# Last stream's weight products of the second and third convolution in fp32r halves, with new orders on all engines

### Which function is being tuned?

```python
def _gcn_layer(x, adj, W, b):
    support = jnp.einsum('bnf,fh->bnh', x, W)
    return jnp.einsum('bnm,bmh->bnh', adj, support) + b
x = jax.nn.relu(_gcn_layer(batch_graph, adj, W1, b1))
x = jax.nn.relu(_gcn_layer(x, adj, W2, b2))
out = _gcn_layer(x, adj, W3, b3)
```

### What does the change do?

Stream 3 joins SUPPORT2_HALVES and SUPPORT3_HALVES, so its four products (two graphs in each of two layers) use `by_nodes` instead of `by_nodes_whole` and wait for `conv1_lo` and `conv2_lo`; these two and `conv1_hi`, `conv2_hi` get a fourth entry. Nearly every other entry of START has a new number too; the core of them:

```diff
--- before.py
+++ after.py
 START = dict(
...
-    gcn_lo=(21.37, 24.99),
-    att_lo=(31.81, 22.98),
-    conv1_w_lo=(28.11, 30.62),
-    conv2_w_lo=(37.37, 40.71),
-    conv3_w_lo=(27.5, 53.22),
-    ah=(50.27, 52.4, 59.99, 56.87, 63.97, 69.26, 65.95, 63.59),
-    conv1=(54.72, 61.71, 71.15, 67.83),
-    conv1_out=(56.37, 63.44, 72.51, 69.27),
-    conv1_hi=(57.23, 64.39, 73.73, None),
-    conv1_lo=(57.7, 65.3, 74.2, None),
-    support2=(58.44, 59.13, 66.29, 67.11, 75.22, 76.3, 70.49, 72.91),
-    support2_out=(60.43, 60.17, 69.01, 68.15, 76.26, 77.34, 76.52, 74.1),
-    conv2=(60.87, 69.6, 78.16, 77.38),
-    conv2_out=(62.15, 70.47, 79.29, 78.14),
-    conv2_hi=(63.26, 71.42, 80.15, None),
-    conv2_lo=(63.69, 72.13, 80.59, None),
-    support3=(64.44, 65.23, 73.46, 74.5, 82.7, 81.62, 79.11, 79.7),
-    support3_out=(None, None, None, None, 83.73, 82.66, None, None),
-    conv3=(75.94, 77.02, 80.58, 81.26, 84.22, 83.42, 82.34, 83.9),
-    residual3=(77.79, 78.13, 82.35, 82.01, 85.05, 84.24, 83.09, 84.61),
-    support3_hi=(67.59, 67.06, 79.03, 76.78, None, None, 80.34, 82.92),
-    support3_lo=(68.01, 71.82, 79.44, 79.75, None, None, 81.28, 83.43),
-    adjT_hi=(64.15, 74.37, None, 46.51),
-    adjT_lo=(68.46, 74.94, None, 76.33),
...
+    gcn_lo=(18.83, 18.14),
+    att_lo=(22.92, 22.22),
+    conv1_w_lo=(30.57, 26.4),
+    conv2_w_lo=(40.65, 50.13),
+    conv3_w_lo=(27.09, 58.93),
+    ah=(52.31, 52.95, 60.01, 58.05, 64.81, 69.29, 65.97, 63.33),
+    conv1=(54.59, 61.67, 70.98, 67.85),
+    conv1_out=(55.8, 63.07, 72.01, 68.89),
+    conv1_hi=(57.15, 64.04, 73.24, 71.11),
+    conv1_lo=(57.61, 64.49, 73.69, 71.57),
+    support2=(59.32, 58.38, 65.23, 66.31, 75.29, 74.57, 73.13, 72.41),
+    support2_out=(60.42, 60.16, 67.72, 67.45, 76.33, 75.61, 74.17, 73.45),
+    conv2=(60.86, 69.63, 76.79, 76.01),
+    conv2_out=(61.86, 70.58, 77.83, 76.77),
+    conv2_hi=(62.85, 72.16, 79.01, 77.72),
+    conv2_lo=(63.29, 72.6, 79.68, 78.4),
+    support3=(64.03, 67.13, 73.85, 77.68, 81.73, 80.65, 79.21, 79.93),
+    support3_out=(None, None, None, None, 82.77, 81.69, None, None),
+    conv3=(70.52, 78.5, 78.86, 81.37, 83.61, 82.81, 82.45, 82.93),
+    residual3=(80.97, 80.63, 80.29, 82.12, 84.43, 83.64, 83.2, 83.99),
+    support3_hi=(65.75, 70.32, 77.57, 78.81, None, None, 81.23, 80.97),
+    support3_lo=(66.95, 70.78, 78.06, 79.35, None, None, 81.65, 82.46),
+    adjT_hi=(64.38, 73.71, None, 39.69),
+    adjT_lo=(68.87, 74.2, None, 69.56),
...
     GCN_HALVES = (0, 1, 2, 3)
     ATT_HALVES = (0, 1, 2, 3)
-    SUPPORT2_HALVES = (0, 1, 2)
-    SUPPORT3_HALVES = (0, 1, 2)
+    SUPPORT2_HALVES = (0, 1, 2, 3)
+    SUPPORT3_HALVES = (0, 1, 2, 3)
```

More of the change, by code:

```diff
@@ L6 @@
 START = dict(
[L7 to L10, removed]
-    gcn_lo=(21.37, 24.99),
-    att_cols=(20.0,),
-    att_hi=(22.0,),
-    att_lo=(31.81, 22.98),
-    conv1_w_hi=(27.04,),
-    conv1_w_lo=(28.11, 30.62),
-    conv2_w_hi=(36.54,),
-    conv2_w_lo=(37.37, 40.71),
-    conv3_w_hi=(25.64,),
-    conv3_w_lo=(27.5, 53.22),
-    bias_less_one=(26.22,),
-    stats0=(3.13, 4.78, 7.93, 7.62, 9.33, 9.02, 12.99, 14.12),
-    variance0=(3.58, 5.4, 8.38, 8.24, 9.78, 9.64, 14.43, 14.57),
@@ L24 @@
[L24 to L85, removed]
-    ah=(50.27, 52.4, 59.99, 56.87, 63.97, 69.26, 65.95, 63.59),
-    ah_out=(53.6, 53.34, 60.74, 59.84, 67.33, 70.03, 66.71, 64.81),
-    ah_lo=(54.24, 53.84, 61.24, 60.93, 68.32, 70.44, 67.2, 65.9),
@@ L100 @@
-    support3_out=(None, None, None, None, 83.73, 82.66, None, None),
-    conv3=(75.94, 77.02, 80.58, 81.26, 84.22, 83.42, 82.34, 83.9),
-    residual3=(77.79, 78.13, 82.35, 82.01, 85.05, 84.24, 83.09, 84.61),
-    store=(177.79, 178.13, 182.35, 182.01, 185.05, 184.24, 183.09, 184.61),
+    keep_warm=(6.53, 8.24, 10.11, 12.28),
+    heads_hi=(10.8,),
+    heads_lo=(11.71,),
+    gcn_hi=(17.44,),
+    gcn_lo=(18.83, 18.14),
+    att_cols=(19.62,),
+    att_hi=(21.5,),
+    att_lo=(22.92, 22.22),
@@ new lines @@
+    conv1_w_hi=(22.03,),
+    conv1_w_lo=(30.57, 26.4),
+    conv2_w_hi=(37.28,),
+    conv2_w_lo=(40.65, 50.13),
+    conv3_w_hi=(26.12,),
+    conv3_w_lo=(27.09, 58.93),
+    bias_less_one=(34.74,),
+    stats0=(3.06, 5.02, 8.75, 9.07, 10.03, 9.72, 12.32, 12.64),
+    variance0=(3.51, 5.47, 9.62, 9.52, 11.3, 11.2, 13.62, 14.31),
+    scale0=(3.77, 5.73),
+    normalise0=(5.57, 6.7, 11.4, 10.88, 12.99, 13.3, 16.26, 16.57),
+    scale0p=(None, 9.88, 11.56, 14.57),
+    transpose0g=(6.03, 7.29),
@@ new lines @@
+    relu0g=(6.52, 7.78),
+    project0g=(7.46, 8.9),
+    project_out=(10.09, 16.73, 18.13, 25.41),
+    transform=(10.96, 17.81, 19.14, 26.44),
+    transform_out=(12.15, 19.01, 21.03, 27.73),
+    to_nodes=(12.8, 22.02, 28.08, 30.31),
+    nodes_out=(13.5, 23.04, 30.36, 32.67),
+    scores=(13.19, 19.69, 24.44, 28.52),
+    mask_scores0=(14.54, 21.85, 27.19, 31.39),
+    tanh0=(15.79, 23.52, 29.41, 33.41),
+    mask_scores1=(17.21, 22.98, 25.79, 29.87),
+    tanh1=(19.48, 24.46, 28.47, 31.23),
@@ new lines @@
+    attend=(20.99, 25.57, 31.01, 34.72),
+    attend_out=(22.55, 26.75, 32.18, 36.07),
+    back=(23.99, 27.64, 33.06, 37.16),
+    residual0=(24.82, 25.16, 28.8, 28.46, 34.23, 33.89, 39.37, 38.05),
+    degrees=(18.99, 18.67, 16.88, 18.34),
+    lap_a=(24.62, 32.63, 23.61, 33.73),
+    adj_mask=(21.65, 39.71, 35.55, 19.32),
+    lap_b=(25.62, 29.89, 15.63, 27.83),
+    lap_c=(28.52, 37.05, 31.26, 38.47),
+    transpose0=(None, 11.86, 14.16, 18.37),
+    relu0=(None, 12.62, 15.02, 20.43),
+    relu0_lo=(None, 13.71, 15.67, 21.06),
@@ new lines @@
+    project=(None, 14.71, 16.41, 22.56),
+    normalise1=(25.5, 26.92, 32.52, 29.47, 35.75, 34.57, 41.65, 39.11),
+    square1=(27.24, 30.83, 34.62, 35.27, 38.57, 40.26, 43.85, 40.66),
+    scale1=(29.09, 31.84, 35.35, 37.62, 39.84, 42.74, 46.29, 41.47),
+    transpose1=(27.09, 32.66, 33.5, 32.84, 36.15, 40.48, 42.81, 40.71),
+    relu1=(28.21, 33.15, 37.02, 35.01, 36.76, 41.06, 45.99, 41.7),
+    relu1_lo=(29.14, 33.56, 37.72, 37.0, 38.39, 44.04, 49.38, 42.22),
+    gcn=(29.61, 34.03, 38.32, 37.61, 39.44, 45.12, 49.87, 43.03),
@@ new lines @@
+    gcn_out=(31.0, 35.16, 40.09, 38.72, 40.87, 46.31, 51.09, 44.56),
+    laplacian=(31.87, 35.69, 41.76, 39.33, 41.64, 46.85, 51.64, 46.07),
+    residual1=(32.78, 36.61, 43.32, 41.26, 42.55, 48.41, 52.81, 47.12),
+    normalise2=(33.3, 37.33, 44.95, 41.96, 43.06, 49.12, 53.53, 48.02),
+    square2=(35.67, 38.18, 46.64, 42.34, 43.45, 49.6, 53.97, 48.46),
+    scale2=(36.26, 39.04, 47.23, 43.54, 44.32, 53.64, 54.56, 52.13),
+    transpose2=(33.72, 39.16, 45.84, 42.64, 43.74, 51.76, 53.94, 49.16),
@@ new lines @@
+    relu2=(34.35, 40.0, 46.38, 43.17, 45.37, 52.79, 54.88, 50.02),
+    relu2_lo=(34.83, 40.48, 46.79, 43.71, 45.98, 54.43, 55.38, 50.48),
+    wh=(36.45, 40.96, 48.2, 44.18, 47.16, 56.72, 56.0, 50.96),
+    wh_out=(37.82, 41.96, 49.24, 45.63, 48.86, 58.15, 57.03, 53.33),
+    spread=(39.04, 42.49, 49.82, 46.18, 49.71, 59.2, 57.57, 53.86),
+    z_out=(39.44, 42.92, 51.02, 47.04, 50.28, 59.64, 57.9, 54.63),
+    logits=(39.91, 44.37, 51.48, 47.51, 50.9, 60.61, 58.3, 55.11),
+    exp=(41.32, 44.98, 51.92, 47.82, 51.53, 61.47, 58.77, 55.42),
@@ new lines @@
+    reciprocal=(41.91, 45.53, 52.44, 48.36, 52.06, 62.0, 59.57, 56.49),
+    normalise_probs=(42.38, 45.76, 53.28, 48.6, 52.92, 62.5, 59.8, 56.72),
+    product=(43.97, 46.62, 54.11, 49.05, 53.37, 63.21, 60.35, 57.62),
+    elu_exp=(44.72, 48.2, 55.14, 51.27, 54.37, 64.68, 61.21, 58.51),
+    elu_relu=(45.21, 48.8, 55.71, 51.69, 54.79, 65.1, 61.63, 58.93),
+    residual2=(45.66, 49.71, 56.16, 52.49, 58.48, 65.56, 62.08, 59.62),
+    stats3=(47.69, 50.16, 56.61, 53.2, 59.25, 66.41, 62.53, 60.07),
@@ new lines @@
+    variance3=(48.28, 50.81, 57.07, 55.29, 59.94, 66.86, 63.19, 60.52),
+    scale3=(48.95, 51.07, 57.33, 55.55, 60.25, 67.12, 63.45, 61.31),
+    normalise3=(50.53, 52.3, 59.15, 57.39, 63.89, 68.26, 65.26, 62.58),
+    residual2_bias=(74.94, 75.63, 65.87, 65.18, 68.18, 70.26, 76.31, 77.0),
+    ah=(52.31, 52.95, 60.01, 58.05, 64.81, 69.29, 65.97, 63.33),
+    ah_out=(53.06, 53.7, 60.77, 59.89, 66.02, 70.05, 66.73, 64.95),
+    ah_lo=(53.79, 54.12, 61.19, 60.79, 67.59, 70.47, 67.28, 66.1),
+    conv1=(54.59, 61.67, 70.98, 67.85),
@@ L104 @@
+    support3_out=(None, None, None, None, 82.77, 81.69, None, None),
+    conv3=(70.52, 78.5, 78.86, 81.37, 83.61, 82.81, 82.45, 82.93),
+    residual3=(80.97, 80.63, 80.29, 82.12, 84.43, 83.64, 83.2, 83.99),
+    store=(180.97, 180.63, 180.29, 182.12, 184.43, 183.64, 183.2, 183.99),
     load_x=(0, 2, 3.5, 5),
```

### Where does the old version spend its time?

How to read it: one execution, slowest core, us unless ns; L and a number is a source line. 1 busy time by engine, 2 the same in 40 slices (tenths; PEclk the granted TensorE clock), 3 DMA queues, 4 the chain that set the end, 5 groups by cost and what they waited for, 6 DMA issues and landing times.

```text
span 90.2 us, 2322 instructions; the slowest of 8 cores (88.7 to 90.2 us)
## 1 busy us (share of the span) xinstructions
PE 83.6 (93%) x798; PEld 75.9 (84%) x798; DVE 69.0 (77%) x214; ACT 65.9 (73%) x180; POOL 54.7 (61%) x130
## 2 busy tenths in 40 slices
PE   5979389999999999999999989999999999999970
PEld 5969278987988877999899978979999999999940
DVE  0244679999968998999999999989999345237680
ACT  6011555399999999996998999999995974377210
POOL 3140574305999897788788869893870960794000
PEclk9999999999999999999999999999999999999999
DMA  1998999950000000000000000000000000003055
GB/s 48 111 232 238 270 272 230 329 184 13 0 7 4 0 11 4 0 0 7 0 0 0 0 0 0 4 0 7 0 0 0 0 11 0 0 0 116 1 176 172
DMA packets 6155, 5.52 MB, mean 61 GB/s; under 512 B 640, under 2 KB 5376, under 8 KB 6144
## 3 DMA queue, kind: packets, MB, share of 16 engines
q1 hardware_dynamic: 6144, 5.38, 22.8%
HBM read 4.33 MB, written 1.05 MB: 60 GB/s over the span
## 4 chain that ended last, share of the span: by engine, by line
PE 52%; DVE 29%; DMA 8%; issue 4%; SPq 2%; ACT 1%; DVEq 0%
PE bank L795 27%; PE score_ps L795 21%; DMA x_in<-x 8%; DVE hT_r_lo L677 4%; DVE scores_sb L692 4%; DVE xn L663 4%; DVE x_res L702 3%; DVE u L712 3%; DVE x_res L718 2%; PE bank L846 2%; DVE x_out L777 1%; ACT scores_sb L534 1%; PE bank L896 1%; DVE probs L727 1%; DVE stats L635 1%
## 5 line engine op out<-in xcount | busy, mean ns | idle before, releaser
L401 POOL TENSOR_TENSOR rstd<-rstd,minus_half 128x1 f32<-128x1 f32 x16 | 9.2, 573 | 1.3
L692 DVE TENSOR_TENSOR scores_sb<-score_ps,adjT 128x1024 f32<-128x1024 f32 x8 | 9.6, 1218 | 0.4 <-issue 0.3
L534 ACT ACTIVATE scores_sb<-scores_sb 128x1024 f32<-128x1024 f32 x8 | 8.3, 1060 | 2.2 <-DVE scores_sb L692 2.1
L630 DVE BATCH_NORM_STATS2 stats<-x_in 128x6 f32<-128x256 f32 x8 | 3.2, 419 | 6.1 <-DMA x_in<-x 6.1
L795 PE MATMUL score_ps<-zeros 128*128 128x128 f32 x36 | 6.7, 346 | 1.0 <-POOL zeros L359 1.0
L795 PEld LDWEIGHTS score_ps<-zeros 128*128 128x128 f32 x36 | 6.2, 259 | 1.0 <-POOL zeros L359 1.0
L500 ACT ACTIVATE squared<-xn 128x256 f32<-128x256 f32 x16 | 6.7, 419 | 0.2 <-DVE xn L663 0.2
L663 DVE TENSOR_SCALAR xn<-x_res,sums 128x256 f32<-128x256 f32 x16 | 5.6, 360 | 0.1
L458 POOL TENSOR_TENSOR x_res<-x_res,b_sb 128x256 f32<-128x256 f32 x8 | 5.6, 730 | 0.0
L412 POOL TENSOR_TENSOR rstd<-rstd,minus_half 128x1 f32<-128x1 f32 x8 | 5.0, 625 | 0.0
L575 ACT ACTIVATE hT<-bank,columns_sb 128x256 f32<-128x256 f32 x8 | 3.8, 472 | 1.6 <-PE bank L795 1.5
(11 more groups left out here) (199 smaller groups left out, 344.0 us busy)
## 6 DMA issues: line engine op xcount, KB each, us to landing
out_x<-x_out SPq DMA_DIRECT2D x8, 128.0 KB, 1.8
x_in<-x SPq DMA_DIRECT2D x3, 256.0 KB, 6.9
W_sb<-w_conv SPq DMA_DIRECT2D x3, 256.0 KB, 6.0
adjT<-adj_t SPq DMA_DIRECT2D x4, 128.0 KB, 6.5
adj_in<-adj SPq DMA_DIRECT2D x4, 128.0 KB, 5.7
x_in<-x SPq DMA_DIRECT2D x2, 128.0 KB, 3.0
Wp_sb<-w_heads SPq DMA_DIRECT2D x1, 256.0 KB, 4.9
Wg_sb<-w_gcn SPq DMA_DIRECT2D x1, 256.0 KB, 5.3
```

The lines of the kernel that those rows point to most:

```text
L401: nc.gpsimd.tensor_tensor(inv_std, inv_std, minus_half[:, 0:1], ALU.pow).then_inc(s_rstd[l], 1)
L534: nc.scalar.activation(t, t, ACT.Tanh).then_inc(s_tanh[i], 1)
L692: nc.vector.tensor_tensor(scores_sb[s % SCORE_BUFFERS][:, part(i, HALF), :].rearrange("p r (c n) -> p (r c) n", n=PN), score_ps[:, part(i, ...
```

### How long did it take before?

| what | value |
|---|---|
| time, median of 3 | 91.35 us |
| profiled execution's own time | 92.01 us |
| its span (slowest core, core 5) | 90.2 us; the cores 88.7 to 90.2 |
| TensorE matmul (PE) | 83.6 us, 93% |
| TensorE weight load (PEld) | 75.9 us, 84% |
| VectorE (DVE) | 69.0 us, 77% |
| ScalarE (ACT) | 65.9 us, 73% |
| GpSimd (POOL) | 54.7 us, 61% |
| chain that ended last | PE 52%, DVE 29%, DMA 8%, issue 4% |

### Faster or slower?

Run time went up by 0.98%.

The changed kernel took 92.23 us (median of 6 executions, 91.78 to 93.65) against 91.35 us for the kernel before (6 executions); the ratio is 1.0098, with a 95% interval of 1.0067 to 1.0128. It is about 0.9 us slower, where 0.55 us faster was predicted, and lies outside the range. The execution at 93.65 us had one die at a lower clock and is not in the ratio.

A forecast was written before the change was run, and what follows sets the result against it. The prediction took TensorE, busy 6.00 of 6.00 us from 72 to 78 us in the convolutions, to set the end. Its sum was 91.35 - 0.6 (halves) + 0.05 (casts and subtractions showing) = 90.8 us, range 90.2 to 91.5.

The forecast's parts named there:

- What the halves give: TensorE, convolutions: four whole products of 0.87 us become four in halves of six matmuls, 0.72 us each, giving back 0.6 us.
- What the cast and the subtraction cost: VectorE, convolutions: 2.2 us more work, last stream answers 1.1 us later, twice; other streams' products cover it, at most 0.1 us shows.
- What the early orders do: From 30 to 40 us, VectorE and ScalarE nearly full: a new order wins or loses some tenths, counted as nothing.
- What the tail does: End of the kernel: the tail of last sum and store stays as it was.
- The strongest way to the slower side: Last layer: TensorE waits once for all 1.1 us of cast and subtraction, giving 91.9 us; slower by over 0.2% had chance 0.17.

### Why was the prediction wrong?

The main cause of the slower time is that the new order of GpSimd's steps puts 256-column sums and remainders beside four centrings on VectorE (the tensor_scalar that centres a graph ahead of the second or third layer's norm). These took 0.71, 0.75, 0.84 and 0.63 us instead of 0.34 us, in the one stretch in which VectorE and TensorE pass the work of the first layer, the attention with tanh, back and forth. With nothing changed in the new kernel but GpSimd's order before 35 us, so that only one- and two-column work runs beside them, all four took 0.34 to 0.35 us, the time from graph 0's attention sum (the one on VectorE that ends the first layer) to graph 4's fell from 11.03 to 10.05 us, and the kernel took 91.17 us instead of 92.23 us.

Point by point:

- **What the halves give.** Predicted: a whole product costs TensorE 0.87 us, one in halves 0.72 us, four of them give 0.6 us. Right. With the four products whole again in the changed kernel, the time from graph 4's attention sum to the last sum was 51.67 us instead of 51.11 us, 0.56 us more, and the kernel took 92.59 us instead of 92.23 us.
- **What the cast and the subtraction cost.** Predicted: they lengthen the last stream's answer by 1.1 us twice, and at most 0.1 us of it shows, since other streams' products cover it. Right: from 53 to 87 us no core of the changed kernel lists a wait of TensorE for one of them, and with them the halves still gave 0.56 of the 0.60 us.
- **What the early orders do.** Predicted: some tenths either way, counted as nothing. This step failed. From the first tanh to the fifth of the eight attention sums the changed kernel takes 19.82 us against 18.65 us before, 1.17 us more. I had read that VectorE is busy 9.55 us and ScalarE 9.92 us of the 10 us from 30 to 40 us, and concluded that an order could move only some tenths there, either way. I had not asked whether an instruction's duration depends on what GpSimd does beside it, though the kernel before had one such row, a centring of 0.54 us among fifteen of 0.35. Of the 1.17 us, 0.98 us came back when GpSimd's order was changed. The other 0.19 us belong to the orders of the other engines or to what was not looked at; no run separates them. Nor are the four centrings all that GpSimd stretches: with them free, core 5 still shows a VectorE product of two SBUF operands of 0.95 us at 19.03 us and a sum of 0.65 us at 66.58 us, where their like take 0.42 us.
- **What the orders of the convolutions do.** The prediction gave them no term. With the four products whole in the new orders it was 28.11 us from the first cast of the convolutions to the last sum, against 27.91 us before, so they cost 0.2 us (0.27 us counted from the fifth attention sum). With the old orders put back ahead of the convolutions and the new ones kept in them the kernel took 91.14 us, the time of the kernel before, and from graph 4's attention sum on it was only 0.25 us shorter than that; TensorE lost 0.35 us there in one wait where the two orders meet.
- **What the tail does.** Predicted: it stays. From the end of the last sum to the end of the span the changed kernel takes 2.94 us against 2.48 us (mean over the cores). Bringing the last four stores of the kernel before about as close together as in the changed one gave 2.71 us, and a time of 91.16 us against 91.14 us, which is no difference. So a few tenths lie here whose cause stays open.

The sum with measured terms: from the fifth attention sum to the last sum it is 51.45 - 51.74 = -0.29 us (the halves -0.56 us, the new orders +0.27 us), the front before it takes 1.17 us more, and the first tanh comes some 0.3 us earlier in the new order (15.19 us, mean of five kernels with it, against 15.47 us in the three experiments with the old one; the profile of the kernel before is left out of that mean, as its first tanh comes at 16.04 us, and at 16.83 and 17.16 us on two of its cores). The tail adds 0.36 us (2.84 us in the mean of the seven kernels with the new order of the convolutions, against 2.48 us in the one profile of before). That makes +0.96 us, where +0.88 us was measured. The first tanh and the tail scatter by some tenths between cores, so the closeness is worth little; the first two terms do not, and they alone make +0.88 us.

The strongest way to the slower side that the prediction named, TensorE waiting once for the whole cast and subtraction in the last layer, gave 91.9 us, near the measured time. It didn't happen: no such wait is in the trace. That its size fits is luck.

With the four centrings free of GpSimd's wide work the kernel has a ratio of 0.9941 (0.9909 to 0.9973), which is what the prediction expected of the change. That agreement is partly luck: from the first tanh to the last sum it is only 0.11 us shorter than the kernel before (70.28 against 70.39 us), and on the chip of that run the kernel before took 91.65 us, where it took 91.05 to 91.35 us on the others. Against the changed kernel, the trace says 1.00 us (70.28 against 71.28 us) and the medians, from different chips, 1.06 us (91.17 against 92.23 us); the two ratios would make it 1.4 us, because the kernel before was slower on that chip.

### What carries over to other kernels?

When an order of instructions changes, durations can change as well: look for one instruction that occurs often and has a few long cases, and see what GpSimd was doing at its start. Put GpSimd's one- and two-column steps beside VectorE's SBUF-to-SBUF work, and its full-width work beside VectorE instructions that read PSUM. A price read off one form of an instruction holds for operands in the same memories only, and a step moved into a gap leaves one where it stood if it had covered a wait there; see first which instruction waits, and for what.

### What did the runs show of the hardware?

- A VectorE tensor_scalar from SBUF to SBUF (128x256, fp32) takes 0.34 to 0.35 us, and 0.54 to 0.85 us when a 256-column GpSimd tensor_tensor has begun before it. It then ends some 0.15 us after that operation: on core 5 of the changed kernel 0.57, 0.61, 0.70 and 0.49 us of it were left at its start, and it took 0.72, 0.76, 0.84 and 0.63 us. A scalar_tensor_tensor with both inputs in SBUF takes 0.42 us alone and, beside such work, 0.76 to 1.01 us in the centrings of that form and 0.64 us in the changed kernel's sum at 67.60 us. The mask product, 1.21 us, and the sums of 0.42 us that read PSUM stay as they are.
- Who starts first decides, even by 0.01 us: the same pair of instructions gave 1.00 and 0.73 us on one core and 0.42 and 1.00 us on another. The Trainium skill, page "SBUF — State Buffer", section "Who interferes with whom", says that VectorE and GpSimd share a pair of SBUF ports, that a VectorE instruction in a two-port mode contends with GpSimd for it, as does one with two SBUF inputs when the GpSimd instruction reads SBUF, and that "Whoever issues first gets the shared pair for the whole instruction". The trace agrees, by these four numbers.
- GpSimd work of one or two columns did not block. With GpSimd's order changed and the four centrings free, core 5 shows one that began 0.13 us into a power over two columns (dinv) of 0.70 us and took 0.35 us:

```profile
24.85 0.70 POOL L421 TENSOR_TENSOR dinv<-dinv,minus_half 128x2 f32<-128x2 f32 x1
...
24.98 0.35 DVE L663 TENSOR_SCALAR xn<-x_res,sums 128x256 f32<-128x256 f32 x1
```

  By the sentence of the Trainium skill just quoted that power would have held the pair to its end at 25.55 us; here the measurement decides.
- Once the loads are in, the eight cores of one kernel keep the same distances between steps, within 0.05 us of their mean. A core that differs, as one did by 0.93 us when it won two such races, is an experiment for free.
